# Capping the exponentials of the time steps on two engines, with eight PSUM banks and six buffers

### Which function is being tuned?

```python
u = einsum('bld,hd->blh', x, W_x) + b_x
g = sigmoid(einsum('bld,hd->blh', x, W_g) + b_g)
h = conv(u) + conv_b                                  # three taps along the rows of a sample
u = u * g + h * (1.0 - g)
dt = softplus(einsum('bld,hd->blh', x, W_dt) + b_dt).mean(axis=(0, 1))   # one value per channel, 512 in all
dt = clip(dt, 0.001, 2.0)
A = -softplus(A_raw)
A_d = exp(A * dt[:, None])                            # everything of the state space model waits for dt
...
```

### Which lines change?

GpSimd caps the exponentials of units 8 to 19 only. For units 0 to 7 VectorE adds the bias to the projection, takes the minimum with 40 and writes this to `spt` (`capped`), and ACT takes the exponential of that in place. The time steps use all eight PSUM banks (0 to 3 as well, once the first projections and gates have been read), and `spt` has six buffers. From unit 10 the logarithm runs two units behind the exponential. VectorE's queue has a new order: `convolve` is split into `taps` and `mix`, and `decay_consts` stands ahead of the convolutions. A constant's semaphore is merged into another at the start of the kernel.

```diff
@@ -203,7 +203,7 @@
         posD, tabl, tabl_hi, tabl_lo = place(
             R2 + 4 * size(DC, H), R3, ("posD", [B, LT, B], F32R), ("tabl", [LT + 2, D]), ("tabl_hi", [P, D], F32R),
             ("tabl_lo", [P, D], F32R))
-        spt, spj = place(R4, R5, ("spt", [P, 4, 512]), ("spj", [P, 2, 512]))
+        spt, spj = place(R4, R5, ("spt", [P, 6, 512]), ("spj", [P, 2, 512]))
         yT, r1, h0r, xb, xg, bT_hi, bT_lo, hn = place(
             R4 + size(P, L), R5, ("yT", [P, 2, HC, P]),
             ("r1", [P, 4, D]), ("h0r", [P, 4, D]), ("xb", [P, 3, D]), ("xg", [P, 4, DX]), ("bT_hi", [P, 2, DC, P], F32R),
@@ -398,6 +398,9 @@
 
 
         EXP_CAP = 2.3538526683702e17
+        dt_bank = lambda q: (4, 5, 6, 7, 4, 5, 6, 7, 0, 1, 2, 3, 4, 5, 6, 7, 0, 2, 4, 5)[q]
+        DVE_CAPS = range(2 * HC)
+        POOL_CAPS = [q for q in range(HC * NB) if q not in DVE_CAPS]
         AHEAD = 4
         SV = 2 * QN // HC
         turns = lambda j: [("uT", j, k) for k in range(B // 4)]
@@ -467,8 +470,11 @@
 
         def log1p(act, q):
             w = BLOCKS[BLOCK_ORDER[q // HC]][1]
-            act.wait_ge(sem("dt_capped"), q + 1)
-            act.activation(spt[:, q % 4, 0:w], spt[:, q % 4, 0:w], ACT.Ln, bias=onec[:]).then_inc(sem("dt_ln"), 1)
+            if q in DVE_CAPS:
+                act.wait_ge(sem("dt_exp"), q + 1)
+            else:
+                act.wait_ge(sem("exp_capped"), POOL_CAPS.index(q) + 1)
+            act.activation(spt[:, q % 6, 0:w], spt[:, q % 6, 0:w], ACT.Ln, bias=onec[:]).then_inc(sem("dt_ln"), 1)
 
         def patches(ps):
             return ps[:, 0:KT * ROWS].rearrange("p (k b hp) -> p k hp b", k=KT, hp=HP)
...
@@ -672,11 +678,11 @@
                 linked[0] += 1
                 ins_.then_inc(sem("pool_link"), 1)
 
-            for q in range(HC * NB):
+            for q in POOL_CAPS:
                 w = BLOCKS[BLOCK_ORDER[q // HC]][1]
                 pool.wait_ge(sem("dt_exp"), q + 1)
-                pool.tensor_scalar(spt[:, q % 4, 0:w], spt[:, q % 4, 0:w], EXP_CAP, None, ALU.min).then_inc(
-                    sem("dt_capped"), 1)
+                pool.tensor_scalar(spt[:, q % 6, 0:w], spt[:, q % 6, 0:w], EXP_CAP, None, ALU.min).then_inc(
+                    sem("exp_capped"), 1)
 
             pool.wait_ge(sem("kernel_sum"), HC)
             pool.wait_ge(sem("c_ps"), len(C_RING))
@@ -768,14 +774,18 @@
                 n0, w = BLOCKS[nb]
                 pe.wait_ge(sem("xT"), ready_tiles(nb))
 
-                if q >= 4:
-                    pe.wait_ge(sem("dt_read"), q - 3)
+                held = [k for k in range(q) if dt_bank(k) == dt_bank(q)]
+                if held:
+                    pe.wait_ge(sem("dt_read"), held[-1] + 1)
+                elif dt_bank(q) < 4:
+                    pe.wait_ge(sem("v_init"), NB)
+                    pe.wait_ge(sem("gate"), NB)
                 elif q >= 2:
                     pe.wait_ge(sem("xT"), NT)
                 else:
                     pe.wait_ge(sem("h0_copied"), NT)
                 for dc in range(DC):
-                    mm = split3(pe, bank[4 + q % 4][:, 0:w], WT[0][0][:, dc, j * P:(j + 1) * P],
+                    mm = split3(pe, bank[dt_bank(q)][:, 0:w], WT[0][0][:, dc, j * P:(j + 1) * P],
                                 WT[0][1][:, dc, j * P:(j + 1) * P], xT_hi[:, dc, n0:n0 + w],
                                 xT_lo[:, dc, n0:n0 + w], dc == 0, dc == DC - 1)
                 mm.then_inc(sem("dt_mm"), 1)
...
@@ -871,6 +881,9 @@
                         continue
                     if c >= 2:
                         pe.wait_ge(sem(read), c - 1)
+                    held = [k for k in range(HC * NB) if dt_bank(k) == first + c % 2]
+                    if c >= NB and held:
+                        pe.wait_ge(sem("dt_read"), held[-1] + 1)
                     for dc in range(DC):
                         mm = split3(pe, bank[first + c % 2][:, 0:w], WT[wt][0][:, dc, j * P:(j + 1) * P],
                                     WT[wt][1][:, dc, j * P:(j + 1) * P], xT_hi[:, dc, n0:n0 + w],
@@ -1166,11 +1179,20 @@
                 act.preload_act_table_set("natural_log_exp_and_others")
                 for q in range(first, end):
                     w, j = BLOCKS[BLOCK_ORDER[q // HC]][1], q % HC
-                    act.wait_ge(sem("dt_mm"), q + 1)
-                    act.activation(spt[:, q % 4, 0:w], bank[4 + q % 4][:, 0:w], ACT.Exp,
-                                   bias=vec[:, bdt0 + j:bdt0 + j + 1]).then_inc(sem("dt_exp"), 1)
-                    if q > first:
+                    if q in DVE_CAPS:
+                        act.wait_ge(sem("dt_capped"), DVE_CAPS.index(q) + 1)
+                        act.activation(spt[:, q % 6, 0:w], spt[:, q % 6, 0:w], ACT.Exp).then_inc(sem("dt_exp"), 1)
+                    else:
+                        act.wait_ge(sem("dt_mm"), q + 1)
+                        act.wait_ge(sem("dt_read"), q - 5)
+                        act.activation(spt[:, q % 6, 0:w], bank[dt_bank(q)][:, 0:w], ACT.Exp,
+                                       bias=vec[:, bdt0 + j:bdt0 + j + 1]).then_inc(sem("dt_exp"), 1)
+                    if first < q <= 2 * HC:
                         log1p(act, q - 1)
+                    elif q >= 2 * HC + 2:
+                        log1p(act, q - 2)
+                if end > 2 * HC:
+                    log1p(act, end - 2)
                 log1p(act, end - 1)
 
             time_steps(0, AHEAD)
...
@@ -1445,23 +1467,37 @@
             for k in range(2):
                 dve.memset(ur[:, k].rearrange("p (a c) -> p a c", c=B)[:, ::N // B + 1, :], 0.0).then_inc(sem("conv_consts"), 1)
 
-            def convolve(j, nb):
+            def taps(j, nb):
                 c, (a, b) = j * NB + nb, reached(nb, 1)
                 dve.wait_ge(sem("v_init"), c + 1)
-                dve.wait_ge(sem("gate"), c + 1)
                 u, v = ur[:, j % 2], hb[:, j % 2, a:b]
                 link(dve.scalar_tensor_tensor(v, u[:, a:b], ncw[:, j, 0:1], v, ALU.mult, ALU.add))
                 link(dve.scalar_tensor_tensor(v, u[:, 2 * B + a:2 * B + b], ncw[:, j, 2:3], v, ALU.mult, ALU.add))
+
+            def mix(j, nb):
+                c, (a, b) = j * NB + nb, reached(nb, 1)
+                dve.wait_ge(sem("gate"), c + 1)
+                u, v = ur[:, j % 2], hb[:, j % 2, a:b]
                 link(dve.tensor_tensor(v, v, gb[j % 2][:, a:b], ALU.mult))
                 dve.tensor_tensor(v, u[:, B + a:B + b], v, ALU.subtract).then_inc(sem("mixed"), 1)
+
+            def convolve(j, nb):
+                taps(j, nb)
+                mix(j, nb)
+
+            def capped(q):
+                w, j = BLOCKS[BLOCK_ORDER[q // HC]][1], q % HC
+                dve.wait_ge(sem("dt_mm"), q + 1)
+                dve.tensor_scalar(spt[:, q % 6, 0:w], bank[dt_bank(q)][:, 0:w], vec[:, bdt0 + j:bdt0 + j + 1], 40.0,
+                                  ALU.add, ALU.min).then_inc(sem("dt_capped"), 1)
 
             def taken(k):
                 w, j = BLOCKS[BLOCK_ORDER[k // HC]][1], k % HC
                 dve.wait_ge(sem("dt_ln"), k + 1)
                 if k >= 2:
                     dve.wait_ge(sem("dt_read"), k - 1)
-                dve.scalar_tensor_tensor(spj[:, k % 2, 0:w], bank[4 + k % 4][:, 0:w], vec[:, bdt0 + j:bdt0 + j + 1],
-                                         spt[:, k % 4, 0:w], ALU.add, ALU.max,
+                dve.scalar_tensor_tensor(spj[:, k % 2, 0:w], bank[dt_bank(k)][:, 0:w], vec[:, bdt0 + j:bdt0 + j + 1],
+                                         spt[:, k % 6, 0:w], ALU.add, ALU.max,
                                          accum_out=dts[:, j, k // HC:k // HC + 1]).then_inc(sem("dt_read"), 1)
 
             def decay_consts():
@@ -1472,18 +1508,29 @@
                 link(dve.reciprocal(winv[:], winv[:]))
 
             for q in range(AHEAD):
-                taken(q)
-            for nb in range(3):
-                convolve(0, nb)
-            for q in range(AHEAD, 2 * HC - 1):
-                taken(q)
-            convolve(0, 3)
-            for q in range(2 * HC - 1, 2 * HC + 2):
-                taken(q)
+                capped(q)
+                if q >= 2:
+                    taken(q - 2)
+            taken(AHEAD - 2)
+            taken(AHEAD - 1)
+            decay_consts()
+            convolve(0, 0)
+            convolve(0, 1)
+            for q in range(AHEAD, 2 * HC):
+                capped(q)
+            taps(0, 2)
+            taken(4)
+            taken(5)
+            mix(0, 2)
+            taken(6)
+            taken(7)
+            taps(0, 3)
+            taken(8)
+            mix(0, 3)
+            taken(9)
+            taken(10)
             convolve(0, 4)
-            taken(2 * HC + 2)
-            decay_consts()
-            for q in range(2 * HC + 3, HC * NB):
+            for q in range(11, HC * NB):
                 taken(q)
 
             dve.wait_ge(sem("dt_read"), HC * NB)
```

(10 more changed lines are left out.)

### What did one profiled run look like?

How to read it: one execution, slowest core, us unless ns; L and a number is a source line. 1 busy time by engine, 2 the same in 40 slices (tenths; PEclk the granted TensorE clock), 3 DMA queues, 4 the chain that set the end, 5 groups by cost and what they waited for, 6 DMA issues and landing times.

```text
span 484.2 us, 10063 instructions
## 1 busy us (share of the span) xinstructions
PE 444.6 (92%) x3208; PEld 375.2 (77%) x3208; DVE 334.0 (69%) x1000; ACT 309.5 (64%) x708; POOL 154.5 (32%) x247
## 2 busy tenths in 40 slices
PE   7988988889899999999998979999999999999982
PEld 5768976767678878878887867878878888888862
DVE  6696645767999334334888968897857548864694
ACT  1773449677965464316666657777787677776882
POOL 5000013484000000002233376377467634526012
PEclk8899999899999999989999989999999999999998
DMA  7944169500029842983511122022222225321421
GB/s 176 198 156 121 48 205 332 175 0 1 1 62 260 201 116 59 219 247 90 196 45 33 67 76 79 11 75 91 84 83 77 78 87 186 104 74 56 142 63 57
DMA packets 54159, 53.62 MB, mean 111 GB/s; under 512 B 24888, under 2 KB 47708, under 8 KB 52828
## 3 DMA queue, kind: packets, MB, share of 16 engines
q1 hardware_dynamic: 50428, 44.46, 34.1%
q0 software_dynamic: 2784, 7.63, 4.2%
q10 hardware_dynamic: 896, 0.89, 0.6%
HBM read 32.40 MB, written 20.58 MB: 109 GB/s over the span
## 4 chain that ended last, share of the span: by engine, by line
PE 48%; DVE 13%; ACT 5%; issue 4%; DMA 4%; SPq 1%; DVEq 0%; ACTq 0%; POOLq 0%
PE bank L1090 12%; PE bank L921 9%; PE bank L461 5%; PE bank L463 4%; PE bank L462 4%; PE bank L997 4%; PE bank L1077 3%; PE bank L941 3%; DVE bsth L1721 1%; PE bank L989 1%; PE bank L1058 1%; ACT U L498 1%; DMA got<-expert_y 1%; DMA xg<-sorted_x 1%; DMA out_dram<-acc 1%
## 5 line engine op out<-in xcount | busy, mean ns | idle before, releaser
L1090 PE MATMUL bank<-w,hr 128*128 (+1 forms) x384 | 92.2, 385 | 7.4 <-DVE ysd L1742 4.3
L1090 PEld LDWEIGHTS bank<-w,hr 128*128 128x128 f32 x384 | 71.1, 191 | 19.0 <-issue 7.8
L678 POOL TENSOR_SCALAR spt<-spt 128x512 f32<-128x512 f32 (+1 forms) x20 | 26.3, 1335 | 80.3 <-ACT spt L1170 80.2
L1294 ACT ACTIVATE hr<-bank,gsel 128x128 f32<-128x128 f32 x128 | 47.9, 460 | 4.7 <-PE bank L1077 4.6
L761 POOL DMA_INDIRECT expert_y<-ysb,toid x32 | 32.7, 1022 | 46.6 <-DVE ysb L1739 37.4
L921 PE MATMUL bank<-Tb,U 68*32 68x68 f32 x1024 | 46.1, 359 | 0.9 <-issue 0.9
L1282 ACT ACTIVATE hn<-bank,nmrh,rsh 128x512 f32<-128x512 f32 x48 | 37.3, 779 | 13.5 <-DVE nmrh L1730 13.4
L1721 DVE BATCH_NORM_STATS2 bsth<-bank 128x6 f32<-128x512 f32 x48 | 33.3, 693 | 15.8 <-PE bank L463 15.3
L921 PEld LDWEIGHTS bank<-Tb,U 68*32 68x32 f32 x1024 | 40.7, 141 | 4.4 <-issue 3.9
L461 PE MATMUL bank<-w_hi,bT_hi 128*128 (+1 forms) x96 | 41.9, 437 | 0.0
L463 PE MATMUL bank<-w_hi,bT_lo 128*128 (+1 forms) x96 | 37.9, 395 | 0.0
(11 more groups left out here) (314 smaller groups left out, 1158.0 us busy)
## 6 DMA issues: line engine op xcount, KB each, us to landing
Tb<-ssm_kernels SPq DMA_DIRECT2D x16, 680.0 KB, 7.4
sorted_x<-zpad SPq DMA_DIRECT2D x5, 1419.0 KB, 14.7
xg<-sorted_x SPq DMA_DIRECT2D x32, 129.0 KB, 2.1
XI<-in_x_dram SPq DMA_DIRECT2D x12, 288.0 KB, 5.5
got<-expert_y SPq DMA_DIRECT2D x13, 256.0 KB, 4.5
h0r<-h_spill SPq DMA_DIRECT2D x17, 128.0 KB, 2.1
out_dram<-acc SPq DMA_DIRECT2D x17, 128.0 KB
w1raw<-in_L_ffn_w_dram SPq DMA_DIRECT2D x4, 512.0 KB, 15.9
```

The lines of the kernel that those rows point to most:

```text
L678: pool.tensor_scalar(spt[:, q % 4, 0:w], spt[:, q % 4, 0:w], EXP_CAP, None, ALU.min).then_inc(sem("dt_capped"), 1)
L1090: mm = pe.matmul(bank[second_bank(i)][:, 0:D], hr[:, i % 3, c, :], of_expert(i, w2, c), start=(c == 0), stop=(c == HC - 1))
L1294: last = act.activation(hr[:, i % 3, c, :], bank[turn_bank(i)][:, c * P:(c + 1) * P], ACT.Relu, scale=gain[:, c:c + 1], bias=shift[:, c:c ...
```

### How fast was the old version?

| what | value |
| --- | --- |
| busy share of the span | PE 92%, DVE 69%, ACT 64%, POOL 32% |
| units 0 to 3 | ACT's first exponential starts at 69.86, its last logarithm at 76.58 for 0.72 us |
| the instruction of DVE ahead of its first `taken` | two memsets of `ur`, 69.92 for 0.19 us |
| PE, one long unit without a wait | six matmuls, starts from 70.62 to the next unit's 72.00 |
| units 4 to 19 | ACT's table load at 86.90, first exponential at 88.19; last `taken` at 114.79 |
| long units in steady work, unit to unit | ACT's exponentials start at 98.20, 99.65, 101.10 |
| one long exponential and one long logarithm on ACT | 0.67 us and 0.72 us |
| after unit 19 | sums and clip on DVE, `wmix` on ACT at 116.46, `ur` at 116.62 |

### What did the forecast say?

No engine was full: TensorE, ACT and GpSimd waited in turn; after the change GpSimd sets the pace. The sums end at 110.1 us against 115.5; 5.2 of these 5.4 us were taken, giving 481.8 us, range 479.8 to 484.4.

### Faster or slower?

The edit saved 0.78% of the run time.

The changed kernel takes 483.10 us (median of 12 runs, 480.06 to 484.75) against 486.81 us before (12 runs, 482.55 to 488.92). The ratio of the two is 0.9922 with a 95% interval of 0.9894 to 0.9949: it is faster by 0.8%, or some 3.7 us with 2.5 to 5.2 us by the interval. The profiled execution took 482.51 us, its span is 480.4 us.

What follows compares the result with a forecast made beforehand.

Steps and rivals of the forecast that it cites:

- The chain: Time steps: GpSimd gets unit 8 near 90.4 us, caps twelve unbroken to 108.6; sums end at 110.1 against 115.5.
- stretching beside convolutions: GpSimd's twelve long caps: about 0.7 us extra, single caps taking 1.72 us against 1.46 beside VectorE's convolutions.
- ACT's later start in the first units: Units 0 to 3: ACT starts about 0.9 us later, as VectorE caps only after its constants (70.1 us).
- the 1 us won there in spite of it: First group: ACT loses 2.1 us of waits for GpSimd, so projections start some 1 us earlier.
- DMA is all but idle: Time-step stretch ahead of the powers: DMA hardly used, so the 5.4 us saved there lie on the path.
- The step that was mis-sized: From the time steps to the end: nothing later waits for anything else, so 5.2 of 5.4 us count.
- strongest way to a slower kernel: Before the second group TensorE stands some 5 us, clock falls, VectorE's queue blocks: near 488.5 us; slower by over 0.2%: 0.04.

### Why was the prediction right, and where its sum was too large?

**The main cause.** The time steps use eight PSUM banks in place of four. With four, TensorE had to wait until VectorE, busy with convolutions, had read a bank (3.5 us of waits in the profile before), its clock then fell to 0.63 for a stretch, and GpSimd, which sets the pace of the long units, ran dry three times (2.59 us). With eight banks and nothing else of the change, the chain from the first unit (ACT's table load ahead of it) to the start of the last sum shrinks from 46.22 to 42.55 us, and the kernel takes 483.09 us, no more than with the whole change (483.10 us). Of the chain's 3.67 us, 1.54 are GpSimd's earlier start on the long units and 2.40 the gaps that vanish, less 0.25 for caps that take longer. With the whole change except the banks, it takes 488.0 us, no less than before, and the chain is 48.60 us. The advice on this is in the Trainium skill, page "Perfetto Trace Analysis", section "Matmul Optimizations": all eight PSUM banks should be in use, so that more work can be in flight. The rows of this case agree: waits for a bank went from 3.5 us to none.

**The chain: right.** The forecast was that GpSimd would start the long units near 90.4 us and cap twelve without a break, with some 0.7 us of stretching beside convolutions, until 108.6 us, and that the last sum would end at 110.1. Measured: 90.13, 108.61 and 110.15. The end is met this closely partly by luck: the start came 0.27 us earlier than forecast, and the stretching was 0.96 us (18.48 - 12 x 1.46). ACT's later start in the first units (forecast 0.9 us, measured 1.07) and the 1 us won there in spite of it (measured 1.12) also came as argued. One row was read too widely: DMA is all but idle only from 92 us on; in 88 to 92 us its share was 0.87 before and 1.05 in the changed kernel, which did not hold up the chain.

**What the parts are worth: not told apart in the forecast.** Of the 5.58 us by which the chain became shorter, the banks alone give 3.67. Putting all caps back on GpSimd costs the changed kernel 1.80 us of the chain, putting buffers and logarithms back 0.35. But the changed kernel with all caps on GpSimd took 482.7 us, and with four buffers 483.22 us: neither part can be seen in the time as it stands.

**The step that was mis-sized: 5.2 of the 5.4 us reach the end, since nothing later waits for anything but this chain.** The time fell by 3.7 us (2.5 to 5.2 by the interval), so that 483.1 lies inside the range but 1.3 us above the point. In the profiled execution 0.84 us went between the last sum and the first matmul of the state space stage. Of this, TensorE's own work was 0.11 us late, and it then waited 0.66 us for the stage's first transfer, which was issued as long after the last sum as before (27.31 and 27.29 us) but landed 6.2 us after its issue in place of 4.9. Another 0.7 us went behind the start of that stage (337.3 us in place of 336.6), where the profiled executions of eight kernels, which all do the same work there, took 335.9 to 340.5 us.

The forecast had named, as its strongest way to a slower kernel, that TensorE, now ahead, stands before the second channel group and its clock falls. This came: it stood 2.89 us in place of some 5, and the granted clock was 0.57 in 112 to 116 us. It was priced at more than the whole gain and given a small chance, but it is a small loss that came in all four profiled executions with eight banks whose stand was not filled. In these, TensorE's last matmul ahead of the state space stage started 0.11 to 1.56 us late, and that stage began 0.28 to 1.56 us later after the last sum than the 32.84 us of the executions whose clock stayed up there. With the stand filled by twelve matmuls that nobody reads, the clock stayed at 1.00, the way was 32.84 us again, and the kernel took 480.76 us, 5.4 us below the kernel before in the same rounds. The Trainium skill, page "Perfetto Trace Analysis", section "Matmul Optimizations", asks for matmuls that run back to back, because the engine's power follows its use; the filled stand agrees, with 1.00 in place of 0.57.

**What stays open.** Why 1.5 us of the forecast gain are missing is not shown, and the forecast 5.2 us lies at the edge of the measured interval. For the fall of the clock speaks the gain by filling, yet the intervals of the filled and the plain changed kernel touch (0.9854 to 0.9923 and 0.9894 to 0.9949). Against it speaks the kernel before with eight banks alone: it stood 2.93 us and its clock fell to 0.61, but it gained 3.92 us, all that its chain had won (3.67 us), and filling did not help it (0.9916 without, 0.9931 with). Falls of the clock that come later and differ between executions are a rival: in 204 to 224 us the clock was 1.00 in the profiled execution of the filled kernel and 0.91 in those of the seven others, and in 256 to 268 us it was 0.86 in the changed kernel and 1.00 in the kernel before. Why the transfer landed later was not tried.

### What carries over to other kernels?

Where three engines need about the same time per unit and wait for each other in turn, look first for the resource that is held from the first of them to the last: here a PSUM bank, which is taken by the matmul and freed by the final sum, and more of these were worth more than moving work between engines. Then look at what the freed engine does when it is done early: here it stood, its clock fell, and its next stage of work was 0.11 to 1.56 us late. A change in several parts is worth splitting: here the parts without the banks made the chain 2.38 us longer, and the banks without the other parts gave all of the measured gain.

### What did the runs show of the hardware that was not expected?

- Behind stands of TensorE of 2.89 to 3.39 us the granted clock fell to 0.53 to 0.67 in a stretch of 4 us, and in the kernel with four buffers in two such stretches in a row (0.53 and 0.61). In two kernels that differ only in twelve matmuls put into that stand it was 0.57 and 1.00.
- A cap of 128x512 values took GpSimd 1.46 us in steady work (7.30 / 5) and 1.54 us on average in the changed kernel (18.48 / 12), where single caps beside VectorE's convolutions took up to 2.02 us. VectorE's own cap with a bias, out of PSUM, took 0.68 to 0.75 us.
- The first transfer of the state space stage landed 4.7 to 5.0 us after its issue in seven executions and 6.2 us in the changed kernel's.
